# Graph attention layer: 56 of every 128 columns of source rows looked up by one-hot matmuls instead of gathered

### What is the reference?

```python
h = (x_flat @ W_gat).reshape(M, HEADS, NUM_EXPERTS)      # M = 7744, 4 heads x 4 values
a_src = (h * att_src).sum(-1)
a_dst = (h * att_dst).sum(-1)
e = leaky_relu(a_src[src] + a_dst[dst], negative_slope=0.2)
e_max = segment_max(e, dst, num_segments=M)
ee = exp(e - e_max[dst])
denom = segment_sum(ee, dst, num_segments=M)
alpha = ee / (denom[dst] + 1e-16)
msg = h[src] * alpha[:, :, None]
agg = segment_sum(msg, dst, num_segments=M)
...
out = out + g[..., None] * (gelu(x @ W1[ei] + b1[ei]) @ W2[ei] + b2[ei])   # 4 experts
```

### What was edited?

Of the 128 columns of a chunk, 72 are still gathered. The other 56 are made on TensorE, in 7 groups of 8 columns (112 groups in all).

The number of a source node is split: its low three bits (`high`, 0 to 7) and the upper ones (`low`, 0 to 967, as 8 times 121). The table of 7744 x 16 values lies in SBUF as three bf16 parts that add up to the fp32 value, `parts[q][121, 8, 16, 8]`. For a group, ScalarE's queue loads the upper numbers of its 8 x 128 edges as fp16, the same row in 121 partitions (`spread_low`, 1024 values). VectorE compares them with each partition's number, eight times (`mark`, 121 x 1024 each, out as bf16): this gives one-hot columns. TensorE multiplies: for each of 8 columns, 8 pieces of the table and 3 parts, a matmul with a one-hot 121 x 128 as weights and 128 columns of the table moving, 192 matmuls for a group, summed in PSUM. VectorE keeps the one of 8 nodes that `high` names (`clear`, a multiplication by a 0/1 mask over 1024 elements from PSUM, and `take`, a sum over 1024 to 128). The 4 values of `a_src` aren't looked up; they are computed for each chunk from the 16 values (`weighed`, and a reduction).

One of the two one-hot buffers lies in the SBUF of `h`, which is stored to DRAM before the sort (`h_rows`) and loaded again behind the edge part. The experts now have one PSUM tensor in place of one for each lane, and their steps stand between the groups. The messages of a chunk are cut into five pieces, and `slots` puts at most one piece behind each group; the first stands behind group 16. The search for the starts stands in GpSimd's queue after 24 gathers and the scatter after 40, both in chunk 0, the counting of it on VectorE is spread over groups 0 to 6, and its ring of blocks has 3 places, not 4. The stores of the experts' rows are issued from ScalarE's queue (`keep`), no longer from SyncE's. Several semaphores are shared.

```diff
+                kept, rest = sb("kept", [TP, LC, HI, SRC]), sb("rest", [TP, LC, HE, HI])
+                low_i, low_f = sb("low_i", [128, CH], I32), sb("low_f", [128, CH])
+                low_t = sb("low_t", [128, CH // 128, 128], F16)
...
+                    (kept[:, :, :, :].rearrange("k c i f -> k c (i f)"), rows.rearrange("(c k i) f -> k c (i f)", k=TP, i=HI)),
+                    (h_rows, h[:, :, :].rearrange("p t c -> p (t c)"))],
...
+                    @block.tensor
+                    def _(pe):
+                        pe.wait_ge(low_step, low_after("float"))
+                        for q in range(CH // 128):
+                            ins = pe.transpose(low_ps[:, q // 4, (q % 4) * 128:(q % 4 + 1) * 128], low_f[:, q * 128:(q + 1) * 128], ident[:, :])
+                        ins.then_inc(low_step, 1)
...
+                        for q in range(3):
+                            if q:
+                                a.wait_ge(split, 2 * q)
+                            a.activation(parts[q][:, :, :, :], kept[:, :, :, 0:HE].rearrange("k c i f -> k c f i") if q == 0 else rest[:, :, :, :], ACT.Copy).then_inc(split, 1)
+                        a.wait_ge(low_step, low_after("turned"))
+                        a.activation(low_t[:, :, :].rearrange("p b w -> p (b w)"), low_ps[:, :, :].rearrange("p b w -> p (b w)"), ACT.Copy).then_inc(low_step, 1)
...
+                        sp.wait_ge(low_step, low_after("moved"))
+                        sp.dma_start(low_rows.rearrange("(b w) p -> w b p", w=128), low_t[:, :, :]).then_inc(stored, 16)
...
+                        v.tensor_scalar(low_i[:, :], bits, HI_BITS, LOWS_MASK, ALU.arith_shift_right, ALU.bitwise_and).then_inc(low_step, 1)
+                        v.wait_ge(low_step, low_after("cut"))
+                        v.tensor_copy(low_f[:, :], low_i[:, :]).then_inc(low_step, 1)
...
+                        for q in range(2):
+                            v.wait_ge(split, 2 * q + 1)
+                            v.tensor_tensor(rest[:, :, :, :], kept[:, :, :, 0:HE].rearrange("k c i f -> k c f i") if q == 0 else rest[:, :, :, :],
+                                            parts[q][:, :, :, :], ALU.subtract).then_inc(split, 1)
...
             assert CHUNKS == PAIRS
+            GROUP, ONEHOTS, SPREADS = 8, 2, 3
+            PER = 7
+            MADE = GROUP * PER
+            FETCHED = W - MADE
+            GROUPS = CHUNKS * PER
...
-                ps = [ctx.enter_context(nc.psum_tensor(f"g3_ps{c}", [128, 4, BANK], F32)) for c in both]
+                ps = ctx.enter_context(nc.psum_tensor("g3_ps", [128, 4, BANK], F32))
+                lookup = [ctx.enter_context(nc.psum_tensor(f"g3_lookup{c}", [128, 2, BANK], F32)) for c in two]
...
-                SEARCH, SCATTER = 1, 2
+                SEARCH, SCATTER = 24, 40
+                PIECES, FIRST = 5, 2 * PER + 2
+                slots, at_piece = [[] for _ in range(GROUPS)], 0
+                for G in range(GROUPS):
+                    if G >= FIRST and at_piece < PIECES * CHUNKS and G >= PER * (at_piece // PIECES + 1) + 1:
+                        slots[G].append(at_piece)
+                        at_piece += 1
+                left = range(at_piece, PIECES * CHUNKS)
...
-                            for w in range(W):
+                            for w in range(FETCHED):
+                                if (i, w) == (0, SEARCH):
+                                    g.wait_ge(ps_, pl("block_i"))
+                                    for t in range(NODES + 1):
+                                        if t >= RING:
+                                            g.wait_ge(near_used, t - RING + 1)
+                                        g.indirect_dma_start(near[t % RING], None, ordered.rearrange("(n w) -> n w", w=BLK), bass.IndirectOffsetOnAxis(
+                                            ap=blk[:, t:t + 1].bitcast(U32), axis=0)).then_inc(near_in[t % RING], 16)
+                                if (i, w) == (0, SCATTER):
+                                    g.wait_ge(ps_, pl("place_i"))
+                                    for t in range(NODES):
+                                        g.indirect_dma_start(heads_at, bass.IndirectOffsetOnAxis(ap=place_i[:, t:t + 1].bitcast(U32), axis=0),
...
+                        for G in range(GROUPS):
+                            i, n = divmod(G, PER)
+                            if n in (1, 4):
+                                turn(i, n // 4)
+                            if n in (2, 5):
+                                hidden(i, n // 4)
+                            if n in (3, 6):
+                                outputs(i, n // 4)
+                            pe.wait_ge(marked, G + 1)
+                            if G >= 2:
+                                pe.wait_ge(selected, cleared(G - 2))
+                            for w in range(GROUP):
+                                for l in range(LC):
+                                    for q in range(3):
+                                        ins = pe.matmul(lookup[G % 2][:, w // 4, (w % 4) * 128:(w % 4 + 1) * 128], onehot[G % ONEHOTS][:, l, w * 128:(w + 1) * 128],
+                                                        parts[q][:, l, :, :].rearrange("k f i -> k (f i)"), start=(l == 0 and q == 0), stop=(l == LC - 1 and q == 2))
+                            ins.then_inc(looked, 1)
...
+                        def lay_out(G):
+                            i, n = divmod(G, PER)
+                            if G >= SPREADS:
+                                a.wait_ge(marked, G - SPREADS + 1)
+                            at = i * W + FETCHED + n * GROUP
+                            a.dma_start(spread_low[G % SPREADS][:, :], row(low_rows[at:at + GROUP, :].rearrange("w p -> (w p)")).to_broadcast([TP, GROUP * 128])).then_inc(spread_in[G % SPREADS], 16)
...
+                        def mark(G):
+                            v.wait_ge(spread_in[G % SPREADS], 16 * (G // SPREADS + 1))
+                            if G >= ONEHOTS:
+                                v.wait_ge(looked, G - ONEHOTS + 1)
+                            for l in range(LC):
+                                ins = v.tensor_scalar(onehot[G % ONEHOTS][:, l, :], spread_low[G % SPREADS][:, :], lows[:, l:l + 1], None, ALU.is_equal)
+                            ins.then_inc(marked, 1)
...
+                        def clear(G):
+                            i, n = divmod(G, PER)
+                            v.wait_ge(counted, high_made(i, 3))
+                            v.wait_ge(looked, G + 1)
+                            if G >= 2:
+                                v.wait_ge(selected, taken(G - 2))
+                            v.tensor_tensor(picked[G % 2][:, :, :, :], lookup[G % 2][:, :, :].rearrange("p b (w f i) -> p (b w) f i", f=HE, i=HI),
+                                            mask[i % 2][:, n * GROUP:(n + 1) * GROUP, :].unsqueeze(2).to_broadcast([128, GROUP, HE, HI]), ALU.mult).then_inc(selected, 1)
+
+                        def take(G):
+                            i, n = divmod(G, PER)
+                            v.wait_ge(selected, cleared(G))
+                            if i >= SLOTS:
+                                v.wait_ge(s, after(i - SLOTS, "msg"))
+                            at = FETCHED + n * GROUP
+                            v.tensor_reduce(got[i % SLOTS][:, at:at + GROUP, 0:HE], picked[G % 2][:, :, :, :], AX.X, ALU.add).then_inc(selected, 1)
...
+                        lane_x(0, 0)
+                        for G in range(ONEHOTS):
+                            mark(G)
+                        v.wait_ge(ps_, 1)
+                        for t in range(NODES + 1):
+                            count_low(t)
+                        blocks()
+                        highs_of(0)
+                        v.wait_ge(ready, 1)
+                        for G in range(GROUPS):
+                            i, n = divmod(G, PER)
+                            clear(G)
+                            if G + ONEHOTS < GROUPS:
+                                mark(G + ONEHOTS)
+                            take(G)
+                            if n == 3:
+                                lane_bias(i, 0)
+                            if n == 6:
+                                lane_bias(i, 1)
+                                if i + 1 < CHUNKS:
+                                    highs_of(i + 1)
+                                    lane_x(i + 1, 0)
+                            if n == 2:
+                                lane_x(i, 1)
+                            if i == 0:
+                                for t in range(n * (NODES + 1) // PER, (n + 1) * (NODES + 1) // PER):
+                                    count_near(t)
+                                if n == PER - 1:
+                                    places()
+                            for piece in slots[G]:
+                                messages(piece)
+                        for piece in left:
```

(1 more changed line is left out.)

348 lines of the change are left out of this document (205 added, 143 removed).

### Where does the old version spend its time?

The page is one execution under the profiler, slowest core; times in us unless marked ns, Lnnn a source line. Parts: engine busy times, 40 slices in busy tenths (PEclk is TensorE's granted clock), DMA queues, the critical chain, the costliest instruction groups (busy, mean ns, idle before and its releaser), DMA issues. The chain is left out here.

```text
span 13713.0 us, 173171 instructions
## 1 busy us (share of the span) xinstructions
PE 9379.0 (68%) x41773; PEld 6076.6 (44%) x41773; DVE 8471.7 (62%) x30632; ACT 5332.5 (39%) x12786; POOL 2229.0 (16%) x2261
## 2 busy tenths in 40 slices
PE   2596799985977999999999999998981010001000
PEld 2486677763863544444444444444971000000000
DVE  7656787665777888888888888886657311111112
ACT  2463466652534555555555555554540000000000
POOL 0000000000000000000000000000000677777774
PEclk6797899997988999999999999998985555555555
DMA  0000000000003333333333333332000432222222
GB/s 5 4 1 2 11 1 4 1 3 2 1 7 90 95 93 98 95 94 93 99 93 95 93 99 93 95 93 58 1 3 19 58 23 22 22 22 26 24 21 39
DMA packets 453151, 616.44 MB, mean 45 GB/s; under 512 B 167514, under 2 KB 420979, under 8 KB 431758
## 3 DMA queue, kind: packets, MB, share of 16 engines
q1 hardware_dynamic: 377490, 566.32, 17.0%
q0 software_dynamic: 74592, 38.28, 4.6%
HBM read 369.09 MB, written 44.81 MB: 30 GB/s over the span
## 5 line engine op out<-in xcount | busy, mean ns | idle before, releaser
L1812 PE MATMUL pm_out<-pm_w,pm_tab 128*128 128x484 f32 x8192 | 4018.1, 571 | 0.9 <-DVE pm_w L2056 0.2
L1917 ACT ACTIVATE pm_e<-pm_sums 128x484 f32<-128x484 f32 x4096 | 2318.4, 574 | 1525.5 <-PE pm_sums L1827 1511.4
L2056 DVE SCALAR_TENSOR_TENSOR pm_w<-pm_sums,pm_e 128x484 f32<-128x484 f32 x4096 | 2661.9, 651 | 148.4 <-ACT pm_e L1917 131.7
L2741 POOL DMA_INDIRECT g_got<-gat_sources,ed_idx x2048 | 1982.5, 968 | 690.4 <-issue 674.3
L1812 PEld LDWEIGHTS pm_out<-pm_w,pm_tab 128*128 128x128 f32 x8192 | 1561.7, 192 | 968.9 <-issue 623.6
L2749 PE MATMUL g_ps<-k_ident,g_xs 121*128 121x121 f32 x32 | 10.7, 437 | 2501.9 <-DVE g_xs L2865 2501.9
L1827 PE MATMUL pm_sums<-pm_mv,pm_pick 96*128 96x484 bf16 x4096 | 1518.3, 371 | 44.9 <-DVE pm_w L2056 24.7
L2878 DVE TENSOR_TENSOR g_e<-g_got,g_b 128x512 f32<-128x512 f32 x16 | 11.1, 692 | 1814.4 <-DMA g_got<-gat_sources,ed_idx 1814.3
L2749 PEld LDWEIGHTS g_ps<-k_ident,g_xs 121*128 121x128 f32 x32 | 5.1, 182 | 2505.1 <-DVE g_xs L2865 2505.0
L113 POOL TENSOR_TENSOR xn<-h,s_st 121x1024 f32<-121x1024 f32 x1 | 2.9, 2937 | 5483.6 <-DVE s_st L94 5483.6
L2810 ACT ACTIVATE g_ex<-g_ex 128x1024 f32<-128x1024 f32 x16 | 16.9, 1056 | 2188.6 <-DVE g_ex L2893 2188.6
(11 more groups left out here) (563 smaller groups left out, 18280.1 us busy)
## 6 DMA issues: line engine op xcount, KB each, us to landing
pm_tab<-in_L_ffn_tables SPq DMA_DIRECT2D x128, 2048.0 KB, 8.0
pm_mv<-pm_parts SPq DMA_DIRECT2D x3072, 60.5 KB, 2.4
g_got<-gat_sources,ed_idx POOLq DMA_INDIRECT x2048, 2.6
pm_gb<-pk_threshold_rows SPq DMA_DIRECT2D x128, 242.0 KB, 7.7
gat_running<-g_rec SPq DMA_DIRECT2D x16, 1536.0 KB, 5.7
gat_expert_rows<-g_y SPq DMA_DIRECT2D x32, 242.0 KB
g_y<-gat_expert_rows SPq DMA_DIRECT2D x4, 1936.0 KB
gat_heads<-ed_same SPq DMA_DIRECT2D x4, 1024.0 KB
```

What stands on the lines that cost most here:

```text
L1812: pe.matmul(out[:, hd % 2, 0:CHUNK], tab[hd % 2][:, t, :], w[:, t % NW, :], start=(t == 0), stop=(t == KT - 1)).then_inc(used, 1)
L1917: a.activation(e[:, t % NW, :], sums[:, t % NB, 0:CHUNK], ACT.Exp).then_inc(exp_ready, 1)
L2056: v.scalar_tensor_tensor(out=w[:, t % NW, :], in0=sums[:, t % NB, 0:CHUNK], scalar=0.0, in1=e[:, t % NW, :], op0=ALU.is_gt, op1=ALU.mult). ...
L2741: g.indirect_dma_start(got[c][:, w, :], None, rows, bass.IndirectOffsetOnAxis(ap=idx[:, i * W + w:i * W + w + 1].bitcast(U32), axis=0)).th ...
```

### How fast was the old version?

| what | value |
|---|---|
| median of 3 runs | 13705.27 us |
| span of the profiled execution | 13713.0 us |
| first gather issued by line 2741 | 10675.3 us |
| last one issued | 13486.5 us |
| TensorE / VectorE / GpSimd busy over the span | 68% / 62% / 16% |

### What did the forecast say?

GpSimd's issue of gathers bounds the edge part: 327 us for chunk 0 and fifteen chunks at 104 give 1887 instead of 2812, -925, plus 14 in front: 12795 us, 6.6% faster; range of 8 in 10 from 12680 to 13060.

### Faster or slower?

The edit saved 7.2% of the run time.

| | before | after |
|---|---|---|
| median of the timed runs, us | 13704.69 | 12714.59 (12711.57 to 12718.58) |
| ratio to before, 95% interval | | 0.9277 [0.9265, 0.9290] |
| span of the profiled execution, us | 13713.0 | 12712.4 |
| first gather of the edge part to the end of the last | 2812.1 | 1806.7 |
| from there to the end of the last scan | 19.2 | 18.9 |

The change makes the kernel 7.2% faster; the forecast was 6.6% (12795 us). The 1000.6 us between the two spans come in four pieces, read from the timelines. The stages before the layer, whose code is the same, ran 13.7 us faster in this execution. From the last norm step to the sort it takes 15.2 us longer, and from the sort's start to the first gather 3.6 us longer. The gathers' part is 1005.4 us shorter. The tail is the same. What has to be explained is the 1005.4, of which I had forecast 925.

A forecast was written before the change was run, and what follows sets the result against it.

The forecast's parts named there:

- A steady chunk: Edge part, GpSimd's side: 72 gathers at 1.25 us, plus 6 for messages and 8 for comparisons, 104 us a chunk.
- The comparisons: VectorE's 56 new one-hot comparisons a chunk would stretch GpSimd's gathers by 8 us, between bounds of 0 and 21.
- rival 4: Edge chunks: GpSimd loses the comparisons' whole time, 21 us a chunk; 12990 us in all; chance 0.08.
- The messages: Edge chunks: gathers stretched by VectorE's message instructions cost GpSimd 6.3 us a chunk, the same after the change.
- Chunk 0: First edge chunk, with search, starts' round trip and scatter, paced partly by VectorE: all gathers in at 327 us.
- 6 more at about 1.3: Search in the first chunk: per group, three key-block counts at 0.67 us at once, then six at about 1.3 us.
- The pair: TensorE's lookups: one bf16 weight load and matmul of 128 columns takes 58 ns, 192 of them 11.1 us a group.
- rival 1: Edge chunks: TensorE is the bound, its load-and-matmul costing 66 to 92 ns; 12835 us at 81 ns; chance 0.2.
- Rival 3: Edge chunks: VectorE is the bound through slow-form comparisons, 110 us a chunk; 12820 us in all; chance 0.06.
- -925 + 14: Whole kernel: GpSimd's part ends 925 us earlier; added in front are 8 us before the sort and 6 behind it.
- rival 2: TensorE's lookups: load and matmul cost about 104 ns, from issue, load or a 1.2 GHz clock; 13285 us; chance 0.1.
- rival 5: TensorE's lookups: load not hidden and clock low, 203 ns each, 39 us a group; slower, 15350 us; chance 0.04.

### Why was the prediction right, and where its sizes were off?

**The bound.** Right. GpSimd's gathers set the time before and after; a pitch of 1.245 us, and VectorE's longest wait is for them. With a third of TensorE's work gone nothing is gained, and with the comparisons gone 89 us are, a steady chunk's share of it wholly in the gathers' own lengths.

**A steady chunk, 104 us forecast, 97.3 measured.** Two terms were too large. The comparisons: 8 us forecast, 3.6 by the trace, 4.2 by the run without them. My own factors, 15 to 20 meetings in a chunk at 0.2 to 0.25 us, give 3 to 5, and I took 8, above them; of a run of eight comparisons two gathers lose 0.24 and 0.34 us. The Trainium skill ("SBUF — State Buffer", Who interferes with whom) says that a VectorE instruction in a mode that uses both ports and one of GpSimd block each other for the whole instruction. In kind the trace agrees: 193 of 220 gathers whose early part a comparison covers are over 40 ns longer. My full price of that rule, all of the comparisons' 21 us (rival 4), did not come: GpSimd lost 3.6 to 4.2. The messages: the 6.3 us that I took for stretched gathers in before were 3.3 of those, about 3.2 of a pause, 3.46 us in place of 0.30, once in each 128 gathers. I read one window's sum and gave it one cause. The pause is not in the changed kernel's chunks, nor in the run that only drops gathers; what causes it stays open. These two terms are 7 us a chunk, 101 us in 15 chunks, and with the opposite miss of chunk 0 (21 us) the whole of the 80. That the sum was no further off is in part luck: the two errors have opposite signs.

**Chunk 0, 327 us forecast, 347.6 measured.** To the search 53 against 51.7, right. The seven groups 15.5 us each against 19.3: the step that fails is "6 more at about 1.3". With three places these six arrive every 1.9 us or so, since a place is free only behind its count; the run with five places takes 25 us out. The round trip 45 against 36, the scatter 78 against 81, the last gathers 41 against 43.

**TensorE.** The pair 58 ns forecast, 55.8 measured, a group 11.1 against 10.9 us. The Trainium skill ("TensorE: Matmul & The Clock Gate", Back-to-back issue gap) has 81 ns for this; the trace does not agree, and rival 1 fell with it. The clock was right at 2.4 GHz for most of a chunk but not for all: 0.93 on the mean of one. Its idle time is not the 2 to 3 us before each group that I named; most groups follow each other within 1.5 us, and once a chunk there is a gap of 14 to 18 us, because the experts' matmuls wait for a copy (L2827 for `g_xT`: 208 us in 12 waits) that stands in ScalarE's queue behind the messages' exp, and that waits for VectorE and the gathers. The group behind the gap starts at the low clock and takes 12.1 to 13.4 us. The gap costs nothing while GpSimd is the bound. In the round trip of the starts TensorE stands still for 42.8 us, not 20, and the group behind takes 24.9 us, with a dozen pauses of up to 3.5 us between its pairs, whose cause is open. GpSimd's scatter outlasts both.

**VectorE.** 62 us a chunk forecast, 60.3 measured; comparisons 0.41 us each in a run of eight. Rival 3 fell.

**Around it.** Ahead of the sort +8 forecast, +15.2 measured, all of it the wait for the two transfers; behind it +6 against +3.6. The reload of `h` and the tail cost nothing, as forecast.

**The sum.** -925 + 14 forecast. Measured: -1005.4 + 18.8, and 13.7 that the earlier stages differed between the two executions. Rivals 2, 4 and 5 did not come: no pair at 104 ns at the high clock, gathers at 1.04 us on the mean, no load in the open.

### What carries over to other kernels?

When one engine issues small transfers at a fixed pitch, moving part of them to an idle engine is worth the pitch times their number, less what the helpers' instructions take from the issuing engine; price that from single pairs in the timeline. Before a window's rest is given one cause, list its gaps and its long instructions apart. Where the work moved is a whole number of groups, try one group more: the receiving engine's busy time in the old balance holds slow starts that vanish when it becomes the bound, and it may be ahead when the steady part begins, which a sum by steady chunks does not show. And a chunk that is not steady (here 348 of 1807 us) deserves its own schedule.

### What did the runs show of the hardware that I had not expected?

- The granted clock follows TensorE's gaps within a chunk: 0.79 with two parts, 0.92 with three and one gap of 14 to 18 us, 0.90 with one one-hot buffer and a gap of 4.6 us before each group, 0.99 with 8 groups and no such gap. A group at full clock takes 10.88 us, the one behind the gap 12.59.
- GpSimd's pause of 3.4 to 3.6 us in every chunk of 128 gathers is in no kernel with 72 or 64 gathers a chunk.
- A gather can be held longer than the instruction beside it: 3.02 us beside a multiplication of 2.28 that began 0.07 us earlier, its end 0.8 us behind the multiplication's, as in the earlier trace rows.
